# A two-layer graph network on 8 cores: pair 0's features and the value weights lead the load queues, and pair 0's values are made ahead of the product of the query and key weights

## The chip, the cores and the metric

One Trainium2 chip, 8 cores, each working on its own eighth of the batch with no exchange between them. The metric is the time on the device, in microseconds, of the slowest of the eight cores; the median over runs counts. TensorE is called PE here, its weight loads PEld, VectorE DVE, ScalarE ACT, GpSimd POOL and SyncE SP.

## What is computed

The batch is 64 graphs of 128 nodes with 256 features, with one 128x128 adjacency matrix for all. Two graph layers follow one another, each added to its input and normalised over the features:

```python
# layer 0 (Wq, Wk, Wv are 256x256)
q = einsum('bnd,ed->bne', x, Wq); k = einsum('bnd,ed->bne', x, Wk); v = einsum('bnd,ed->bne', x, Wv)
rel = adjacency.T * einsum('bnd,bmd->bnm', q, k)
rel = rel / norm(rel, axis=2)
x1  = layernorm(x + einsum('bnm,bmd->bnd', rel, v))
# layer 1: 8 heads of 32, masked softmax attention
q, k, v = split(x1 @ w_qkv)
attn = softmax(where(mask == 0, -inf, q @ k.T * 32**-0.5))
o = (attn @ v) @ w_proj + b_proj
out = layernorm(x1 + o + layernorm(o) * gamma + beta)
```

Since q k^T = x Wq^T Wk x^T, layer 0's queries and keys are never made: M = Wk^T Wq (or its transpose) is made once on each core, and u = M x^T takes the place of both.

## The kernel before

Each core has 8 graphs, handled as 4 **pairs** (S = 2 graphs each; PAIRS = 4). The 256 features are C = 2 chunks of 128 partitions. All arithmetic is fp32; an fp32 matmul stands in the profile as two records, so the four matmuls of a pair's values show as x8, and so do the four of M.

The order of the work is written out by hand, engine by engine, at the end of each engine's block. Nothing is reordered by a scheduler. Semaphores (`wait_ge`, `then_inc`) tie the engines together; eight PSUM banks are handed round by tables (`v0_bank`, `u_bank`, `m_bank` and others).

- **Loads.** SP issues, in this order: wq0 in two slices (`e` = 0, 1; 128 KB each), xT of pair 0 (256 KB), adj (64 KB), xT of pair 1, w_qkv (768 KB), then x and xT of the rest, the vectors and w_proj. ACT issues wk0 in two slices (L307) and then wv0T (256 KB, L308) in `load_weights`. Slice `e` of both wq0 and wk0 raises `wqk0_loaded[e]`.
- **PE**, order at L724 on: `warm_up` (6 bf16 matmuls of zeros, into bank 0), `make_m(e, a)` for e, a in (0,0), (0,1), (1,0), (1,1) (one matmul each; slice e = 0 begins both halves `a` of M, slice e = 1 ends them), `values0(0)` (needs xT of pair 0 and wv0T), `project_u(0)` (needs xT 0 and both halves of M taken out of PSUM), `project_u(1)`, `values0(1)`, `relations(0)` and so on. `make_m` stands from L582 on, `values0` from L591 on, `project_u` from L601 on. `product` (L563 to L567) issues all of the products, so they all stand at L566.
- **Taking results out of PSUM.** M's half 0 is copied to `m_sb` by DVE (L391) and half 1 by ACT (L312); the values of pair 0 are copied by DVE (L404) after M's half 0.
- **Banks.** M's halves lie in banks 1 and 2, the values of pair 0 in bank 3, u of pair 0 in bank 2, u of pair 1 in bank 1. None of these waits for another bank's release around the change.

In the profile the names stand without their numbers: wq_sb is wq0_sb, wk_sb is wk0_sb, v_sb is v0_sb, and xT_sb is any of the four pairs' tiles.

Of the kernel before, what the change touches and what calls it, by code (L numbers as in the profile page):

```python
# [10 lines left out]
def gnn_two_layer_kernel(nc, x, xT, adj, wq0, wk0, wv0T, w_qkv, w_proj, b_proj, gamma, beta, out):  # L11
# [18 lines left out]
    DMA = 16  # L30
# [4 lines left out]
    with ctx:  # L35
# [155 lines left out]
        @block.sync  # L191
        def _(sp):
            def on_rows(v, rows):
                return v.rearrange("(a n) -> a n", a=1).to_broadcast([rows, D])

            def load_x(p):
                sp.dma_start(act[p][:], x[p]).then_inc(x_loaded[p], DMA)

            def load_xT(p):
                sp.dma_start(xT_sb[p][:], xT[p]).then_inc(xT_loaded[p], DMA)  # L200


            for e in range(C):
                sp.dma_start(wq0_sb[:, e], wq0[:, e]).then_inc(wqk0_loaded[e], DMA)
            load_xT(0)
            sp.dma_start(adj_sb[:], adj).then_inc(adj_loaded, DMA)
            load_xT(1)
            sp.dma_start(wqkv_sb[:], w_qkv).then_inc(wqkv_loaded, DMA)
            load_x(0)
            load_xT(2)  # L210
            load_x(1)
            load_xT(3)
            sp.dma_start(gamma_bc[:], on_rows(gamma, 128)).then_inc(vectors_loaded, DMA)
            sp.dma_start(beta_bc[:], on_rows(beta, 128)).then_inc(vectors_loaded, DMA)
            load_x(2)
            sp.dma_start(wproj_sb[:], w_proj).then_inc(wproj_loaded, DMA)
            sp.dma_start(bias_rows[:], on_rows(b_proj, 2)).then_inc(bias_loaded, DMA)
            load_x(3)

            for p, s in ((0, 1), (0, 0), (1, 0), (1, 1), (2, 0), (2, 1), (3, 0), (3, 1)):  # L220
                sp.wait_ge(x2_done[p][s], 1)
                sp.dma_start(out[p][:, s], act[p][:, s]).then_inc(x2_stored, DMA)
            sp.wait_ge(x2_stored, DMA * PAIRS * S)
# [79 lines left out]
        @block.scalar  # L303
        def _(scalar):
            def load_weights():
                for e in range(C):
                    scalar.dma_start(wk0_sb[:, e], wk0[:, e]).then_inc(wqk0_loaded[e], DMA)  # L307
                scalar.dma_start(wv0T_sb[:], wv0T).then_inc(wv0T_loaded, DMA)  # L308

            def take_m(a):  # L310
                scalar.wait_ge(m_made[a], 1)
                nc.scalar.copy(m_sb[:, a], bank[m_bank[a]][:, 0:D]).then_inc(m_taken[a], 1)  # L312

            def take_v0(p):
                scalar.wait_ge(v0_made, p + 1)
                nc.scalar.copy(flat3(v0_sb[p][:]), bank[v0_bank[p]][:]).then_inc(v0_taken[p], 1)

            def take_u(p):
                scalar.wait_ge(u_made, p + 1)
                nc.scalar.copy(flat(u_sb[p][:]), bank[u_bank[p]][:]).then_inc(u_taken[p], 1)  # L320

            def sum_squares(p):
                scalar.wait_ge(relT_made, p + 1)
                for s in range(S):
                    relT = bank[relT_bank[p]][:, s * N:(s + 1) * N]
                    last = nc.scalar.activation(relT, relT, ACT.Square, accum_out=ssq[p][:, s:s + 1])  # L326
                last.then_inc(ssq_done, 1)

            def take_x1T(p):
                scalar.wait_ge(x1T_made, p + 1)  # L330
                nc.scalar.copy(flat(x1T_sb[p][:]), bank[x1T_bank[p]][:]).then_inc(x1T_taken[p], 1)

            def take_queries(p):
                scalar.wait_ge(q_made, p + 1)
                nc.scalar.copy(flat(qT[p][:]), bank[q_bank[p]][:]).then_inc(q_taken[p], 1)

            def take_keys(p):
                scalar.wait_ge(k_made, p + 1)
                nc.scalar.copy(flat(kT[p][:]), bank[k_bank[p]][:]).then_inc(k_taken[p], 1)

            def take_values(p):
                scalar.wait_ge(v1_made, p + 1)
                nc.scalar.copy(flat3(v1[p][:]), bank[v1_bank[p]][:]).then_inc(v1_taken[p], 1)

            def exps(p, r):

                scalar.wait_ge(max_done[r], p + 1)
                for j in range(J):
                    last = nc.scalar.activation(prob[p][:, r, j], bank[score_bank[p][r]][:, j * N:(j + 1) * N], ACT.Exp,  # L349
                                                bias=nmax[p][:, r, j:j + 1], scale=-1.0,  # L350
                                                accum_out=rsum[p][:, r, j:j + 1])
                last.then_inc(exp_done[r], 1)

            def take_pT(p, r):
                scalar.wait_ge(pT_made[r], p + 1)
                nc.scalar.copy(flat3(prob[p][:, r]), bank[pT_bank[p][r]][:]).then_inc(pT_taken[p][r], 1)  # L356

            def take_oT(p):
                scalar.wait_ge(oT_made, p + 1)
                nc.scalar.copy(flat(oT[p][:]), bank[oT_bank[p]][:]).then_inc(oT_taken[p], 1)  # L360

            def make_x2(p, s):

                scalar.wait_ge(rstd_done[2][s], p + 1)
                nc.scalar.activation(act[p][:, s], act[p][:, s], ACT.Identity, bias=offset[p][:, s:s + 1],
                                     scale=rstd[2][p][:, s:s + 1]).then_inc(x2_done[p][s], 1)

            load_weights()
            take_m(1); take_u(0); take_u(1); sum_squares(0); take_u(2); take_v0(1); take_v0(2); take_u(3)
            sum_squares(1); sum_squares(2); take_keys(0); take_queries(0); sum_squares(3); take_x1T(1); take_v0(3)  # L370
            exps(0, 0); take_keys(1); exps(0, 2); exps(0, 3); take_x1T(2); exps(0, 1); exps(1, 1); exps(1, 0)
            exps(1, 3); take_keys(2); take_pT(0, 3); take_pT(0, 0); exps(1, 2); exps(2, 1); take_queries(3)
            exps(2, 2); exps(2, 0); exps(2, 3); take_values(1); take_pT(1, 0); take_oT(0); take_pT(1, 3)
            take_pT(1, 2); take_pT(1, 1); exps(3, 0); exps(3, 3); exps(3, 1); exps(3, 2); take_pT(2, 0)
            take_values(2); take_pT(2, 3); take_pT(2, 2); make_x2(0, 1); take_oT(2); take_pT(3, 2); take_pT(3, 1)
            take_pT(3, 3); make_x2(0, 0); take_pT(3, 0); take_values(3); make_x2(1, 0); take_oT(3); make_x2(1, 1)
            make_x2(2, 0); make_x2(2, 1)

        @block.vector
        def _(dve):  # L380
            def zero():
                nc.vector.memset(zeros[:], 0.0).then_inc(zeros_ready, 1)
# [6 lines left out]
            def take_m(a):  # L389
                dve.wait_ge(m_made[a], 1)  # L390
                nc.vector.tensor_copy(m_sb[:, a], bank[m_bank[a]][:, 0:D]).then_inc(m_taken[a], 1)  # L391
# [10 lines left out]
            def take_v0(p):  # L402
                dve.wait_ge(v0_made, p + 1)
                nc.vector.tensor_copy(flat3(v0_sb[p][:]), bank[v0_bank[p]][:]).then_inc(v0_taken[p], 1)  # L404
# [5 lines left out]
            def mask_relations(p):  # L410
                dve.wait_ge(rel_made, p + 1)
                if p == 0:
                    dve.wait_ge(adj_loaded, DMA)
                nc.vector.tensor_tensor(relm[p][:], bank[rel_bank[p]][:, 0:S * N].rearrange("p (s n) -> p s n", s=S),  # L414
                                        adj_sb[:].unsqueeze(1).to_broadcast([N, S, N]), ALU.mult).then_inc(relm_done, 1)

            def add_layer0(p):

                dve.wait_ge(o0_made, p + 1)
                dve.wait_ge(rnorm_done, p + 1)  # L420
                dve.wait_ge(x_loaded[p], DMA)
                for s in range(S):
                    last = nc.vector.scalar_tensor_tensor(act[p][:, s], bank[o0_bank[p]][:, s * D:(s + 1) * D],
                                                          rnorm[p][:, s:s + 1], act[p][:, s], ALU.mult, ALU.add)
                last.then_inc(y0_done, 1)
# [102 lines left out]
                nc.vector.scalar_tensor_tensor(act[p][:, s], og[p][:, s], rstd[1][p][:, s:s + 1], act[p][:, s],  # L528
                                               ALU.mult, ALU.add).then_inc(y1_done[s], 1)

            zero(); take_m(0); take_v0(0); mask_relations(0); mask_relations(1); add_layer0(0); statistics0(0)
            mean_variance0(0); make_x1(0); mask_relations(2); make_mask(); take_x1T(0); split_bias()
            mask_relations(3); add_layer0(1); statistics0(1); mean_variance0(1); make_x1(1); add_layer0(2)
            maxes(0, 0); statistics0(2); maxes(0, 2); maxes(0, 1); mean_variance0(2); maxes(0, 3); make_x1(2)
# [21 lines left out]
        def _(pe):  # L556
# [164 lines left out]
                    last = nc.tensor.matmul(o, oT[p][:, s, c], wproj_sb[:, c], start=False, stop=(c == C - 1))  # L721
                last.then_inc(pr_made[s], 1)

            warm_up(); make_m(0, 0); make_m(0, 1); make_m(1, 0); make_m(1, 1); values0(0); project_u(0)  # L724
            project_u(1); values0(1); relations(0, (u_taken[1], 1)); relations(1); transpose_relations(0)
            layer0_out(0); values0(2); project_u(2, (ssq_done, 1)); project_u(3, (y0_done, 1))
            transpose_relations(1, (v0_taken[1], 1)); relations(2, (v0_taken[2], 1))
# [56 lines left out]
```

## Time and profile before

| | before |
|---|---|
| time, median of 3 runs | 91.99 us (91.43 to 92.92) |
| the profiled execution's own time | 90.75 us |
| its span (slowest core, core 5) | 89.0 us |
| spans of the eight cores | 85.7 to 89.0 us |
| PE busy | 78.2 us, 88% of the span |
| DVE, ACT, POOL busy | 57.5, 47.5, 42.8 us |
| mean granted TensorE clock of the cores | 0.937 to 0.986 |

The time is the span of the slowest core and what lies around it (90.75 - 89.0 = 1.75 us here). The granted clock is a share of full speed (2.4 GHz): 0.5 is the lower level (1.2 GHz), and 0.81 also occurs in these rows. A line of a timeline joins like instructions: where it starts, how long until the last has ended, the engine, the line in the kernel, the operation, what it writes and reads, how often, and in brackets how long the engine was idle before it and what ended that.

### The profile page before, as it was taken

Reading aid. Unit: us, or ns where it says so; the run is one execution under the profiler, and the core shown is the slowest. Engines: PE = TensorE matmul, PEld = TensorE weight load, DVE = VectorE, ACT = ScalarE, POOL = GpSimd, SP = SyncE. Lnnn points to the kernel's source line nnn. Section 1 sums busy time; section 2 is a strip of 40 time slices with the busy share of each in tenths; the row PEclk is TensorE's granted clock in tenths of the full one; section 3 lists DMA queues with packets and bytes.
Section 4 is the critical chain, followed back from the end, with each engine's and each line's share of the span. In section 5 each row is a group of like instructions: output and inputs, shape, how many; then the busy total and the mean of one; then the engine's idle time right before and its main releaser. Section 6 shows DMA issues by size and latency. Waiting matters only on the chain.

```text
span 89.0 us, 1886 instructions; the slowest of 8 cores (85.7 to 89.0 us)
## 1 busy us (share of the span) xinstructions
PE 78.2 (88%) x606; PEld 65.0 (73%) x606; DVE 57.5 (65%) x256; ACT 47.5 (53%) x185; POOL 42.8 (48%) x85
## 2 busy tenths in 40 slices
PE   4992999999999999999999999999999999967000
PEld 1470888988889887888888888878888888654000
DVE  1001110127308943899999999939899998698960
ACT  0501022020470225289999889998999757842020
POOL 5000000043208070006459399937885899887870
PEclk9999999988888899999999999999999999999975
DMA  1979999840000000000000000000000010121113
GB/s 19 274 143 336 302 305 172 203 163 0 0 7 0 0 0 0 0 4 4 7 0 0 0 0 0 0 7 4 0 11 4 0 59 0 59 66 59 59 59 118
DMA packets 3758, 5.44 MB, mean 61 GB/s; under 512 B 418, under 2 KB 2340, under 8 KB 3748
## 3 DMA queue, kind: packets, MB, share of 16 engines
q1 hardware_dynamic: 3316, 4.79, 18.4%
q10 hardware_dynamic: 432, 0.52, 2.5%
q8 instruction: 5, 0.08, 0.3%
q14 instruction: 5, 0.04, 0.2%
HBM read 4.26 MB, written 1.05 MB: 60 GB/s over the span
## 4 chain that ended last, share of the span: by engine, by line
PE 80%; DMA 8%; DVE 4%; issue 1%; POOL 1%; ACTq 1%; POOLq 1%; ACT 1%
PE bank L566 46%; PE bank L692 9%; DMA wv0T_sb<-wv0T 8%; PE bank L721 7%; PE bank L684 5%; PE bank L706 5%; PE bank L636 4%; PE bank L646 2%; PE bank L719 2%; PE bank L628 1%; DVE stats L443 1%; DVE act L528 1%; ACTq L307 1%; DVE og L520 1%; POOLq L35 1%
## 5 line engine op out<-in xcount | busy, mean ns | idle before, releaser
L349 ACT ACTIVATE prob<-bank,nmax 128x128 f32<-128x128 f32 x64 | 22.7, 409 | 0.4 <-DVE nmax L487 0.4
L291 POOL TENSOR_TENSOR prob<-prob,rinv 128x512 f32<-128x512 f32 x14 | 14.9, 1082 | 5.6 <-DVE rinv L493 5.5
L487 DVE CUSTOM_DVE_ANT_0 bank<-bank,mask_sb 128x128 f32<-128x128 f32 x64 | 16.3, 320 | 1.7 <-PE bank L684 1.7
L349 ACT ACTIVATION_READ_ACCUMULATOR prob<-bank,nmax 128x1 f32 x64 | 15.9, 248 | 0.0
L566 PE MATMUL bank<-x1T_sb,wqkv_sb 128*128 128x256 f32 x64 | 15.0, 387 | 0.0
L566 PEld LDWEIGHTS bank<-x1T_sb,wqkv_sb 128*128 128x128 f32 x64 | 12.2, 195 | 1.6
L247 POOL TENSOR_TENSOR rnorm<-ssq,mhalf_c 128x2 f32<-128x2 f32 x4 | 3.1, 776 | 21.1 <-ACT bank L326 21.1
L258 POOL TENSOR_TENSOR rstd<-var_eps,mhalf_c 128x1 f32<-128x1 f32 (+1 forms) x20 | 11.9, 596 | 1.6
L255 POOL TENSOR_TENSOR var_eps<-mean_var,eps_c 128x1 f32<-128x1 f32 (+1 forms) x20 | 4.0, 202 | 13.8 <-DVE mean_var L436 12.5
L566 PE MATMUL bank<-wv0T_sb,xT_sb 128*128 128x256 f32 x32 | 8.0, 396 | 1.6 <-DMA wv0T_sb<-wv0T 1.6
L692 PE MATMUL bank<-ident,prob 128*128 128x128 f32 x64 | 8.9, 277 | 0.0
L487 DVE DVE_READ_ACCUMULATOR2_ANT nmax<- 128x1 f32 x64 | 8.9, 138 | 0.0
L320 ACT COPY u_sb<-bank 128x512 f32<-128x512 f32 x4 | 2.3, 586 | 11.2 <-PE bank L566 11.2
L566 PEld LDWEIGHTS bank<-wv0T_sb,xT_sb 128*128 128x128 f32 x32 | 6.2, 198 | 2.9 <-DMA xT_sb<-xT 2.1
L692 PEld LDWEIGHTS bank<-ident,prob 128*128 128x128 f32 x64 | 7.1, 141 | 1.5 <-issue 0.6
L721 PE MATMUL bank<-wproj_sb,oT 128*128 128x256 f32 x32 | 8.1, 379 | 0.0
L566 PE MATMUL bank<-xT_sb,m_sb 128*128 128x256 f32 x32 | 8.0, 408 | 0.0
L356 ACT COPY prob<-bank 128x512 f32<-128x512 f32 x13 | 7.2, 604 | 1.2 <-PE bank L692 1.2
L414 DVE TENSOR_TENSOR relm<-bank,adj_sb 128x256 f32<-128x256 f32 x4 | 1.7, 420 | 9.4 <-PE bank L566 9.4
L566 PE MATMUL bank<-wqkv_sb,x1T_sb 128*128 128x256 f32 x32 | 7.7, 382 | 0.0
L566 PEld LDWEIGHTS bank<-xT_sb,m_sb 128*128 128x128 f32 x32 | 6.6, 206 | 1.1
L451 DVE TENSOR_SCALAR act<-act,mean_var,rstd 128x256 f32<-128x256 f32 x10 | 4.7, 506 | 3.1 <-POOL rstd L258 3.0
(68 smaller groups left out, 135.7 us busy)
## 6 DMA issues: line engine op xcount, KB each, us to landing
xT_sb<-xT SPq DMA_DIRECT2D x4, 256.0 KB, 8.0
act<-x SPq DMA_DIRECT2D x4, 256.0 KB, 9.7
out<-act SPq DMA_DIRECT2D x8, 128.0 KB, 1.7
wqkv_sb<-w_qkv SPq DMA_DIRECT2D x1, 768.0 KB, 9.1
wk_sb<-wk ACTq DMA_DIRECT2D x2, 128.0 KB, 2.7
wq_sb<-wq SPq DMA_DIRECT2D x2, 128.0 KB, 3.0
wv0T_sb<-wv0T ACTq DMA_DIRECT2D x1, 256.0 KB, 7.1
wproj_sb<-w_proj SPq DMA_DIRECT2D x1, 256.0 KB, 10.7
```

The source lines that it names most:

```text
L255: nc.gpsimd.tensor_tensor(var_eps[i][p][:, graphs], mean_var[i][p][:, graphs, 1], eps_c[:, graphs], ALU.add).then_inc(var_eps_done, 1)
L258: nc.gpsimd.tensor_tensor(rstd[i][p][:, graphs], var_eps[i][p][:, graphs], mhalf_c[:, graphs], ALU.pow).then_inc(rstd_done_, 1)
L291: nc.gpsimd.tensor_tensor(prob[p][:, r], prob[p][:, r], rinv[p][:, r].unsqueeze(2).to_broadcast([N, J, N]), ALU.mult).then_inc(prob_done[p ...
L349: last = nc.scalar.activation(prob[p][:, r, j], bank[score_bank[p][r]][:, j * N:(j + 1) * N], ACT.Exp, bias=nmax[p][:, r, j:j + 1], scale= ...
L356: nc.scalar.copy(flat3(prob[p][:, r]), bank[pT_bank[p][r]][:]).then_inc(pT_taken[p][r], 1)
L451: return nc.vector.tensor_scalar(act[p][:, s], act[p][:, s], mean_var[i][p][:, s, 0:1], rstd[i][p][:, s:s + 1], ALU.subtract, ALU.mult)
L487: last = nc.vector.tensor_tensor_reduce(out=score, in0=score, in1=mask_sb[:], scale=1.0, scalar=LARGEST, op0=ALU.add, op1=ALU.min, accum_o ...
L566: last = nc.tensor.matmul(out_, l, r, start=(c == 0), stop=(c == C - 1))
L684: last = nc.tensor.matmul(bank[score_bank[p][r]][:, j * N:(j + 1) * N], qT[p][rows, c, s], kT[p][rows, c, s], start=True, stop=True)
L692: last = nc.tensor.transpose(bank[pT_bank[p][r]][:, j * N:(j + 1) * N], prob[p][:, r, j], ident[:])
L706: last = nc.tensor.matmul(bank[oT_bank[p]][HD * r:HD * (r + 1), j * N:(j + 1) * N], v1[p][:, s, h * HD:(h + 1) * HD], prob[p][:, r, j], st ...
L721: last = nc.tensor.matmul(o, oT[p][:, s, c], wproj_sb[:, c], start=False, stop=(c == C - 1))
```

## The change

On SP's load queue, xT of pair 0 is issued ahead of wq0's two slices, and xT of pair 1 ahead of adj. On ACT's, wv0T is issued ahead of wk0's two slices. On PE, `values0(0)` stands ahead of the four `make_m`, and on DVE `take_v0(0)` ahead of `take_m(0)`. No instruction is added or removed.

```diff
@@ sync
+            load_xT(0)
             for e in range(C):
                 sp.dma_start(wq0_sb[:, e], wq0[:, e]).then_inc(wqk0_loaded[e], DMA)
-            load_xT(0)
+            load_xT(1)
             sp.dma_start(adj_sb[:], adj).then_inc(adj_loaded, DMA)
-            load_xT(1)
             sp.dma_start(wqkv_sb[:], w_qkv).then_inc(wqkv_loaded, DMA)
@@ scalar
             def load_weights():
+                scalar.dma_start(wv0T_sb[:], wv0T).then_inc(wv0T_loaded, DMA)
                 for e in range(C):
                     scalar.dma_start(wk0_sb[:, e], wk0[:, e]).then_inc(wqk0_loaded[e], DMA)
-                scalar.dma_start(wv0T_sb[:], wv0T).then_inc(wv0T_loaded, DMA)
@@ vector
-            zero(); take_m(0); take_v0(0); mask_relations(0); ...
+            zero(); take_v0(0); take_m(0); mask_relations(0); ...
@@ tensor
-            warm_up(); make_m(0, 0); make_m(0, 1); make_m(1, 0); make_m(1, 1); values0(0); project_u(0)
+            warm_up(); values0(0); make_m(0, 0); make_m(0, 1); make_m(1, 0); make_m(1, 1); project_u(0)
```

The instructions of PE at the start of the program, before (-) and after (+); L586 is M, L566 with wv0T_sb is the values, L566 with m_sb is u:

```order
 L580 MATMUL bank<-zeros 128x512 x6
+L566 MATMUL bank<-wv0T_sb,xT_sb 128x256 x4
 L586 MATMUL bank<-wk_sb,wq_sb 128x256 x4
-L566 MATMUL bank<-wv0T_sb,xT_sb 128x256 x4
 L566 MATMUL bank<-xT_sb,m_sb 128x256 x8
 L566 MATMUL bank<-wv0T_sb,xT_sb 128x256 x4
```

The four matmuls of the values have moved from behind M to ahead of it, so that M now stands directly ahead of u, which reads M's copy.

The first loads that SP issues, before (-) and after (+):

```order
-L204 DMA wq_sb<-wq 128x256 x2
 L200 DMA xT_sb<-xT 128x512
-L206 DMA adj_sb<-adj 128x128
+L205 DMA wq_sb<-wq 128x256 x2
 L200 DMA xT_sb<-xT 128x512
+L207 DMA adj_sb<-adj 128x128
 L208 DMA wqkv_sb<-w_qkv 128x1536
```

The weights have moved behind pair 0's features. The first 512 KB of this queue are the same three tiles in another order, and all that follows keeps its place but adj, which changes with xT of pair 1. ACT's queue changes in the same way.

## Rows read from the trace of the kernel before

**Rows 1.** Cores: span and mean granted clock.
```profile
core 2: 88.6 us, clock 0.941
core 4: 88.5 us, clock 0.937
core 5: 89.0 us, clock 0.948
core 7: 85.7 us, clock 0.986
```

**Rows 2.** Chain that ended last, core 5: start us, us, what.
```profile
1.64 7.09 DMA wv0T_sb<-wv0T
8.72 0.14 issue
8.86 9.12 PE bank L566 x48
...
77.71 1.05 PE bank L706 x32
```

**Rows 3.** Timeline of PE, core 5, 0 to 14 us.
```profile
1.18 2.74 PE L580 MATMUL bank<-zeros 128*128 128x512 bf16 x6 [1.18 <-DVE zeros L382]
3.71 3.53 PE L586 MATMUL bank<-wk_sb,wq_sb 128*128 128x256 f32 x8
8.86 1.96 PE L566 MATMUL bank<-wv0T_sb,xT_sb 128*128 128x256 f32 x8 [1.61 <-DMA wv0T_sb<-wv0T]
10.66 3.62 PE L566 MATMUL bank<-xT_sb,m_sb 128*128 128x256 f32 x16
```

**Rows 4.** Loads of core 5 by window of issue: tile, queue, KB, us to landing.
```profile
wq_sb<-wq SPq DMA_DIRECT2D x2, 128.0 KB, 3.0
xT_sb<-xT SPq DMA_DIRECT2D x1, 256.0 KB, 6.9
wv0T_sb<-wv0T ACTq DMA_DIRECT2D x1, 256.0 KB, 7.1
adj_sb<-adj SPq DMA_DIRECT2D x1, 64.0 KB, 6.8
xT_sb<-xT SPq DMA_DIRECT2D x1, 256.0 KB, 7.0
```

**Rows 5.** Timeline of SP's issues, core 5.
```profile
0.73 0.85 SPq L204 DMA_DIRECT2D wq_sb<-wq  x2
1.63 0.42 SPq L200 DMA_DIRECT2D xT_sb<-xT  x1
2.10 0.43 SPq L206 DMA_DIRECT2D adj_sb<-adj  x1
2.57 0.43 SPq L200 DMA_DIRECT2D xT_sb<-xT  x1
```

**Rows 6.** Timeline of ACT and DVE, core 5: M's half 1 copied, first use of adj.
```profile
7.28 0.37 ACT L312 COPY m_sb<-bank 128x256 f32<-128x256 f32 x1 [3.88 <-PE bank L586]
16.95 0.43 DVE L414 TENSOR_TENSOR relm<-bank,adj_sb 128x256 f32<-128x256 f32 x1 [5.40 <-PE bank L566]
```

**Rows 7.** Timeline of PE, core 2: the values and u at a lower clock.
```profile
8.38 3.43 PE L566 MATMUL bank<-wv0T_sb,xT_sb 128*128 128x256 f32 x8 [1.93 <-DMA wv0T_sb<-wv0T]
11.60 3.89 PE L566 MATMUL bank<-xT_sb,m_sb 128*128 128x256 f32 x16
```

**Rows 8.** Stretch of core 2: us, PE, PEld, DVE, ACT, POOL, granted clock, DMA, GB/s.
```profile
9.00:10.00 1.00, 1.00 (x4) 0.78 (x3) 0.00 (x0) 0.00 (x0) 0.00 (x0) 0.50 0.96 311
```

**Rows 9.** Timeline of PE, core 0: M's second slice.
```profile
5.68 1.13 PE L586 MATMUL bank<-wk_sb,wq_sb 128*128 128x256 f32 x4 [0.50 <-DMA wq_sb<-wq]
```

**Rows 10.** Timeline of PE, core 3: the longest wait for the values' loads.
```profile
9.31 1.97 PE L566 MATMUL bank<-wv0T_sb,xT_sb 128*128 128x256 f32 x8 [3.54 <-DMA wv0T_sb<-wv0T]
```

**Rows 11.** Stretches of core 5 (columns as rows 8).
```profile
20.00:30.00 10.00, 10.00 (x52) 8.83 (x51) 5.44 (x15) 2.83 (x9) 3.24 (x5) 0.81 0.01 2
30.00:79.00 49.00, 48.72 (x476) 41.16 (x474) 42.99 (x216) 39.13 (x166) 31.51 (x53) 0.99 0.03 10
```

More of the change, by code:

```diff
@@ L529, in add_layer1 @@
                                                ALU.mult, ALU.add).then_inc(y1_done[s], 1)
-            zero(); take_m(0); take_v0(0); mask_relations(0); mask_relations(1); add_layer0(0); statistics0(0)
+            zero(); take_v0(0); take_m(0); mask_relations(0); mask_relations(1); add_layer0(0); statistics0(0)
             mean_variance0(0); make_x1(0); mask_relations(2); make_mask(); take_x1T(0); split_bias()
```

## The prediction, made before the changed kernel ran

> **What bounds the kernel now.** I read the cores first: they end between 85.7 and 89.0 us [rows 1], and core 5 sets the time. Its chain that ended last says by what [rows 2]: it begins with the load of wv0T, issued at 1.64 and landed 7.09 us later, at 8.73; PE takes the values up at 8.86, and from there the chain is PE's own work, one matmul behind another, up to 78.76, where the last pair's tail on ACT, DVE and POOL begins. PE is busy for 48.72 of the 49 us from 30 to 79 [rows 11] and for all of the 10 us before. So there are three parts: a head that ends when a load lands (8.73), a body that PE fills (some 70 us), and a tail (some 10 us). This change touches the head alone. The instant to watch is the one at which PE starts u of pair 0: 10.66 on core 5 [rows 3]. From there on both kernels have the same instructions in the same order, so what u's start moves by, the end moves by, if the clock grants the same.
>
> In the head PE does M early (3.71 to 7.24), while the values' operands are on their way, then is idle for 1.61 us, then makes the values [rows 3]. M hides fully behind the load; the values don't, they stand between the landing and u: 10.66 - 8.73 = 1.93 us.
>
> **The loads.** Both kernels need the same 1 MB before u: wq0, wk0, xT 0 and wv0T, one half on each queue. Before, the weights of M, 512 KB, had landed by 4.2 us (second slice issued at about 1.16 [rows 5] and some 3.0 us to landing [rows 4]), and the other 512 KB at 8.53 (xT 0, 1.63 + 6.9) and 8.73 (wv0T). Tiles of SP's queue land in the order of their issue: xT 0 at 8.5, adj at 2.10 + 6.8 = 8.9, xT 1 at 2.57 + 7.0 = 9.6 [rows 4, 5]. After the change the same bytes stand ahead in each queue when the second slice of M's weights ends as stood ahead when xT 0 and wv0T ended, and that slice is issued as third DMA of its queue, where xT 0 was. So I expect:
> - xT 0 and wv0T land where M's weights did, at 4.2 on core 5 (5.5 on core 0, whose second slice let PE go at 5.68 [rows 9]).
> - M's last slice lands where wv0T did, at 8.73.
> - M's first slice lands before that by the time that 128 KB on each queue take. From the rows: adj, 64 KB, landed 0.4 us behind xT 0, and xT 1, 256 KB, another 0.7 behind adj. 128 KB thus take something between 0.35 and 0.8 us; on the other side stands the first half of the load, where 512 KB took 4.5 us (4.2 to 8.73), which gives 1.1 us for a slice pair. I take 0.75, with 0 (both slices at once) and 1.1 as ends.
>
> A figure of the Trainium skill bears on this step. DMA: Bandwidth & Descriptors, section "Queues, rings and completion order", says that SP and ACT each own one ring on the same 16 DMA engines, that descriptors start in ring order, and that a load is finished only with the slowest of its engines, so that completion isn't first in, first out. The landings above kept their order, but by that rule one lagging engine may hold both slices of M back to the same moment. It is the case of the lower end, 0, and the third rival below gives its price from rows.
>
> **The sum for u's start, core 5.**
> - Values: from 4.2 + 0.14 = 4.34 (the 0.14 is the issue step of [rows 2]). They take 1.96 us at full clock; M's x8 at this very place took 3.53 [rows 3], which I take. They end at 7.87, hidden, if the first slice isn't there sooner.
> - M's first two matmuls: first slice at 8.73 - 0.75 = 7.98, start at 8.12. Four matmuls of this shape took 10.66 - 8.86 = 1.80 us from first start to the next group's start, so two take 0.90: until 9.02. The second slice (8.87) is there by then.
> - M's last two: until 9.92; the last one's results are out 0.16 later (8.86 + 1.96 = 10.82 against 10.66 [rows 3]): 10.08.
> - ACT's copy of M's half 1, now on the path: 0.04 to react (7.24 to 7.28) and 0.37 [rows 3, 6]: 10.49. DVE's copy of half 0 follows the third matmul and is done sooner. The values' copy on DVE, ahead of it now, is over by then.
> - PE reacts in about 0.04: u starts at 10.53.
>
> That is 0.13 us before 10.66. With the slices 1.1 us apart, M's end waits for the second (8.87 + 0.90 + 0.16 + 0.41 + 0.04 = 10.38): a gain of 0.28. With both slices at once it is 8.87 + 1.80 + 0.61 = 11.28: a loss of 0.62. In words: four matmuls of values leave the path (1.80), two to three and a half of M's come onto it, with their drain (0.16) and a copy (0.41) that used to be hidden. It is an exchange of nearly equal pieces.
>
> **Edits that cost nothing.** adj behind xT 1: it lands at about 9.6 in place of 8.9, and its first reader on DVE starts at 16.95 [rows 6]. xT 1 in its place is read 1.8 us after u 0's start, at 12.4, and had landed at 9.6. Were that cover gone, adj's delay would cost at most the 0.7 by which it moves. From w_qkv on nothing moves in the queues. PSUM banks don't meet (M in 1 and 2, values in 3).
>
> **The clock.** The rows show two levels around here. On core 2 PE was idle for 1.93 us behind M, and then ran at a granted clock of 0.50, which is 1.2 GHz [rows 7, 8]: the values took 3.43 us there, not 1.96, and u 3.89, not 3.62, together 1.74 us. Core 3 was idle for 3.54 us and then made the values in 1.97 us [rows 10], so that idle time alone doesn't decide it. After the change PE is idle between warm-up and values (3.92 to 4.34 on core 5), then, if the values run fast, up to 8.12. The last idle stretch before the dense work gets shorter on most cores (values end later than M did, the first slice comes before wv0T did), which speaks for fewer drops; a new early gap, where M used to follow the warm-up without one, speaks for a later rise.
>
> **Forecast.** The profiled execution would go from 90.75 to 90.6. The runs' median is 1.24 above that execution, and I keep that distance: 91.99 - 0.13, so 91.9 us.
>
> **Rivals.**
> - *Relief of the clock, faster.* Where a core that drops to 1.2 GHz for the values sets the time, shorter idle time gives up to 1.74 us back. The unprofiled runs' 1.24 us over the profiled one could be such cores. Against it: in this profile cores 5 and 4 are as late without any such drop; they spend a long stretch at 0.81 (core 5 from 20 to 30 us [rows 11]), while core 7 with a mean of 0.986 ended 3.3 us earlier [rows 1]. Price: 91.99 - 1.24 - 0.13 = 90.6. Chance 0.17.
> - *The early gap costs the clock, slower.* M now stands on the path, and anything that keeps PE at 1.2 GHz there is paid in full. M's four matmuls cost 3.43 and not 1.80: 8.12 + 3.43 + 0.61 = 12.2, u starts 1.6 us late, and u itself takes 0.27 more (core 2's figure) to 1.8 (16 records at the rate of the values' 3.43 for 8 would be 6.9 in place of 3.62; half of that excess). That makes 93.8 to 95.4 if it strikes the slowest core, and less, about 93, if it strikes one that has a microsecond or two to spare, as core 7 has (85.7 [rows 1]). A milder form: where the first 512 KB land at 5.5 and the values run slow, they end at 9.2 and M starts late by 1.7. It decides from the point at which PE is still, or again, at 0.50 when M's first slice lands, on a core within 1.5 us of the slowest. The Trainium skill's TensorE: Matmul & The Clock Gate, section "What's actually happening", has the throttled level as the default that activity releases; by that rule the gap after the warm-up speaks against this change, and core 3's row shows that a gap need not cost anything. Chance 0.20, of it 0.09 beyond 2%.
> - *Both slices land together, or the leading tiles slow all.* M in full behind the landing: +0.62, 92.6. It would show as no pause inside M. Core 3 waited for wv0T till 9.3 [rows 10] and core 0 had its second slice only at 5.5 [rows 9], so the landing is soft by some tenths too. Chance 0.15.
> - *The order of issue doesn't decide the landing:* the values' operands land hardly before M's weights. Then values and M both follow 8.7: 8.87 + 1.80 + 1.80 + 0.61 = 13.1, 2.4 us late, 94.4. Against it: M's weights, first in their queues, landed 4.5 us before the rest. Chance 0.02.
> - *The forecast,* within some 0.5 us of no change: 0.46, its own range 91.4 to 92.4.
>
> **Range and chances.** The relief case reaches to 90.6, the mild clock cases and the joint landing to 93.1; beyond lie about 2 in 10. By these cases it is faster by over 2% (under 90.15) with 0.07, slower by over 2% (over 93.83) with 0.11, and within 2%, about what a measurement of this kernel can tell from no change, with 0.82.
>
> **What would show it.** Right: the values start at 4.3 to 5.7 on all cores, M's last slice lands at 8.0 to 9.3, u starts within 0.3 us of its old start, a wait of ACT for M followed at once by the copy, and then PE's. Wrong: u's start later by over 0.6 us (joint landing, or M's x8 taking over 2 us, with 0.50 granted: the clock), or a first landing well behind 5.5. If the time falls by a microsecond while u's start on a fast core stays, it is the relief of the clock on cores such as 2.

## The result and the profile after

| | before | after |
|---|---|---|
| time, median of 21 runs each | 91.88 us | 92.99 us |
| ratio of the two, with its 95% interval | | 1.0124 (1.0091 to 1.0158) |
| profiled execution: its time, its span | 90.75, 89.0 us | 92.99, 91.2 us |
| spans of the cores | 85.7 to 89.0 us | 88.0 to 91.2 us |
| PE busy | 78.2 us, 88% | 78.8 us, 86% |

The change made the kernel 1.2% slower, clear of the noise by its interval; no change was forecast (91.9 us, range 91.4 to 92.4). A ratio counts only executions in which neither die (cores 0 to 3, 4 to 7) is over 1% longer than the other at a lower clock and which lie within 1.5% of the fastest; medians count all. The cores of the changed kernel, which answer to [rows 1]:

```profile
core 2: 88.4 us, clock 0.947
core 4: 88.0 us, clock 0.949
core 5: 89.0 us, clock 0.956
core 7: 91.2 us, clock 0.957
```

Core 7, the fastest before, is the slowest now. The chain that ended last on it, against [rows 2]:

```profile
0.72 5.72 DMA wv0T_sb<-wv0T
6.58 3.75 PE bank L566 x8
10.33 2.77 PE bank L586 x8
13.64 7.74 PE bank L566 x40
```

The chain still begins with wv0T, but then it runs through the values and M, and nowhere through M's own weights: it is PE that M waits for. PE's timeline on four cores tells the rest (L566 with wv0T_sb is the values, L586 is M, L566 with m_sb is u; [rows 3] and [rows 7] are the like of before). Core 7:

```profile
1.18 2.74 PE L580 MATMUL bank<-zeros 128*128 128x512 bf16 x6 [1.18 <-DVE zeros L382]
6.58 3.75 PE L566 MATMUL bank<-wv0T_sb,xT_sb 128*128 128x256 f32 x8 [2.66 <-DMA wv0T_sb<-wv0T]
10.12 2.96 PE L586 MATMUL bank<-wk_sb,wq_sb 128*128 128x256 f32 x8
13.64 3.69 PE L566 MATMUL bank<-xT_sb,m_sb 128*128 128x256 f32 x16 [0.56 <-ACT m_sb L312]
```

Core 5:

```profile
4.87 3.75 PE L566 MATMUL bank<-wv0T_sb,xT_sb 128*128 128x256 f32 x8 [0.95 <-DMA wv0T_sb<-wv0T]
8.42 2.63 PE L586 MATMUL bank<-wk_sb,wq_sb 128*128 128x256 f32 x8
11.61 3.69 PE L566 MATMUL bank<-xT_sb,m_sb 128*128 128x256 f32 x16 [0.55 <-ACT m_sb L312]
```

Core 2, and core 4:

```profile
4.29 2.90 PE L566 MATMUL bank<-wv0T_sb,xT_sb 128*128 128x256 f32 x8 [0.37 <-DMA wv0T_sb<-wv0T]
7.02 1.03 PE L586 MATMUL bank<-wk_sb,wq_sb 128*128 128x256 f32 x4
8.33 1.13 PE L586 MATMUL bank<-wk_sb,wq_sb 128*128 128x256 f32 x4 [0.29 <-DMA wk_sb<-wk]
```

```profile
6.04 1.97 PE L566 MATMUL bank<-wv0T_sb,xT_sb 128*128 128x256 f32 x8 [2.12 <-DMA wv0T_sb<-wv0T]
```

Three things stand in these rows. The values' operands land anywhere from 4.1 to 6.7 us (values at 4.29 to 6.79 over the eight cores), with a pattern: in each pair of neighbours (0 and 1, 2 and 3, 4 and 5, 6 and 7) one core starts the values at 4.3 to 4.9 and the other at 6.0 to 6.8. The values then take 3.57 to 3.75 us on six of the eight cores, twice the 1.97 of core 4: PE is at half its rate, although the granted clock of these first microseconds is given as 1.00. And M starts when the values end, at 7.0 to 10.2 us. That M waits for its own first slice, as forecast, happens on none of them; only core 2 waits, for the second.

u of pair 0 starts at 10.0 to 13.6 us (mean over the cores 11.53), where it had started at 9.8 to 12.3 (mean 10.68). The latest is now core 7's, 13.64. Before it was core 6's:

```profile
9.52 2.95 PE L566 MATMUL bank<-wv0T_sb,xT_sb 128*128 128x256 f32 x8 [2.29 <-DMA wv0T_sb<-wv0T]
12.26 4.36 PE L566 MATMUL bank<-xT_sb,m_sb 128*128 128x256 f32 x16
```

From u's start to the core's end it is 75.7 us wherever the clock stays up: before, core 7 started u at 10.04 and ended at 85.7 [rows 1]; in the further profile of the changed kernel shown below, 13.97 and 89.7 on one core, 9.00 and 84.7 on another. Where the clock stays up, then, the latest of the eight heads decides.

In these two profiles the head is only half of it. From u's start to the end it is 77.1 us on average before (75.7 to 78.4) and 77.9 after (77.4 to 78.4), because most cores spend a stretch at a granted clock of 0.81. Before, core 5 set the time with u at 10.66 and such a stretch [rows 11], not core 6 with its 12.26. The mean span rose by 1.6 us, 0.85 of it the head and 0.8 the clock. That the head is enough for a loss of 1% is shown by run 4 below, where no core has that stretch.

The loads of core 7 by window of issue, the leading tiles and then M's weights, against [rows 4]:

```profile
wv0T_sb<-wv0T ACTq DMA_DIRECT2D x1, 256.0 KB, 5.7
xT_sb<-xT SPq DMA_DIRECT2D x1, 256.0 KB, 5.5
...
wk_sb<-wk ACTq DMA_DIRECT2D x2, 128.0 KB, 6.3
wq_sb<-wq SPq DMA_DIRECT2D x1, 128.0 KB, 6.0
```

Issued at 0.72, wv0T lands at 6.4. wq0's second slice lands at some 1.6 + 6.0 = 7.6, and wk0's two take 6.3 on median, the slower one 7.0. M's weights are there by 8.7 at the latest, as forecast, while PE is still at the values until 10.1.

### The profile page after: what moved, and what is told of

It reads as the page before. It is cut to its first block, busy times and chain, and to the rows that moved or that the text cites. A ratio compares the mean times of both kernels' runs of the same rounds, so it can differ in the third digit from the quotient of the medians.

```text
span 91.2 us, 1886 instructions; the slowest of 8 cores (88.0 to 91.2 us)
## 1 busy us (share of the span) xinstructions
PE 78.8 (86%) x606; PEld 65.2 (71%) x606; DVE 57.8 (63%) x256; ACT 47.5 (52%) x185; POOL 42.8 (47%) x85
## 3 DMA queue, kind: packets, MB, share of 16 engines
HBM read 4.26 MB, written 1.05 MB: 58 GB/s over the span
## 4 chain that ended last, share of the span: by engine, by line
PE 82%; DMA 6%; DVE 4%; issue 1%; ACT 1%; POOL 1%; POOLq 1%
PE bank L566 46%; PE bank L692 9%; PE bank L721 7%; DMA wv0T_sb<-wv0T 6%; PE bank L684 5%; PE bank L706 4%; PE bank L636 4%; PE bank L586 3%; PE bank L646 2%; PE bank L719 1%; DVE stats L443 1%; DVE act L528 1%; PE bank L628 1%; DVE og L520 1%; POOLq L35 1%
## 5 line engine op out<-in xcount | busy, mean ns | idle before, releaser
L566 PE MATMUL bank<-x1T_sb,wqkv_sb 128*128 128x256 f32 x64 | 14.6, 379 | 0.0
L566 PEld LDWEIGHTS bank<-x1T_sb,wqkv_sb 128*128 128x128 f32 x64 | 11.9, 190 | 1.5
L566 PE MATMUL bank<-wv0T_sb,xT_sb 128*128 128x256 f32 x32 | 10.0, 468 | 2.7 <-DMA wv0T_sb<-wv0T 2.7
L566 PEld LDWEIGHTS bank<-wv0T_sb,xT_sb 128*128 128x128 f32 x32 | 7.4, 236 | 4.8 <-DMA xT_sb<-xT 3.5
L566 PE MATMUL bank<-xT_sb,m_sb 128*128 128x256 f32 x32 | 8.0, 408 | 0.6 <-ACT m_sb L312 0.6
L566 PEld LDWEIGHTS bank<-xT_sb,m_sb 128*128 128x128 f32 x32 | 6.5, 206 | 1.9 <-issue 0.9
L566 PE MATMUL bank<-wqkv_sb,x1T_sb 128*128 128x256 f32 x32 | 7.7, 382 | 0.0
```

What stands on the lines that cost most here:

```text
L566: last = nc.tensor.matmul(out_, l, r, start=(c == 0), stop=(c == C - 1))
```

## The experiments

Each run is timed beside the kernel before on the same chip; ratios are to it. The kernel before takes 90.1 us in these runs, 1.8 less than in those of the result, with higher granted clocks; no profile of it was taken there. In runs 1, 2, 3 and 6 the ratios rest on only two executions of the kernel before (88.36 and 89.58 us), against a median of 90.08 over all 17, so they stand about 1% high, and the medians are given beside them. Where 0.81 did take hold of a core it lasted to the end and made 100 to 104 us of any kernel; the last section counts these.

**1. The load queues alone.** PE and DVE keep the order of before.

```diff
-            warm_up(); values0(0); make_m(0, 0); make_m(0, 1); make_m(1, 0); make_m(1, 1); project_u(0)
+            warm_up(); make_m(0, 0); make_m(0, 1); make_m(1, 0); make_m(1, 1); values0(0); project_u(0)
-            zero(); take_v0(0); take_m(0); ...
+            zero(); take_m(0); take_v0(0); ...
```

> The changed load queues alone, with PE and DVE in the order of before (M, then values). Theory A (the loss is that PE finds nothing to do behind its warm-up, so that the first real work runs at about half rate and ends late): PE is idle from 3.9 to about 8 us, M and the values run at half rate for most of their 16 records, u starts at 13 to 14 us on the slower cores, ratio to before 1.02 to 1.03. Theory B (only the exchange of work on the path counts: M and a copy in place of the values, at full rate): u starts at about 11.6 us, ratio about 1.01.

Measured: ratio 1.0264 (1.0007 to 1.052), median 91.5 us. PE's timeline on core 4:

```profile
8.17 3.78 PE L586 MATMUL bank<-wk_sb,wq_sb 128*128 128x256 f32 x8 [4.25 <-DMA wq_sb<-wq]
11.74 2.55 PE L566 MATMUL bank<-wv0T_sb,xT_sb 128*128 128x256 f32 x8
14.13 3.19 PE L566 MATMUL bank<-xT_sb,m_sb 128*128 128x256 f32 x14
```

The median of before is 90.08 us, 1.6% less. u starts at 11.1 to 14.1 us, 12.50 on average; Theory B had 11.6. M at half rate after the wait (3.46 to 3.78 on all cores) is Theory A, though the values behind it are back near full rate (1.89 to 2.67), sooner than A said. The time fits both theories: its interval holds 1.01 as well as 1.03. One of the six runs took 102.84 us.

**2. The order alone.** The queues of before, values ahead of M on PE and DVE (the last two hunks of the change only).

> The changed order of PE and DVE alone, with the load queues of before. Values wait for wv0T until about 8.7 us, though M's weights are there at 4.2. Theory A: idle for nearly 5 us, then the values at half rate (3.5 us), M behind them in 1.8 to 2.6, the copy: u at about 15 us, ratio 1.035 to 1.05. Theory B: 8.87 + 1.80 + 1.80 + 0.6 = 13.1 us, 2.4 us late, ratio 1.025.

Measured: ratio 1.0523 (1.0405 to 1.0642), median 93.64 us, 4.0% over 90.08; one of the six runs took 103.97 us. Core 2:

```profile
9.18 3.75 PE L566 MATMUL bank<-wv0T_sb,xT_sb 128*128 128x256 f32 x8 [5.26 <-DMA wv0T_sb<-wv0T]
12.72 2.83 PE L586 MATMUL bank<-wk_sb,wq_sb 128*128 128x256 f32 x8
```

u starts at 14.3 to 16.1, on average 15.17, where Theory A said about 15 and Theory B 13.1. The values take 3.75 us on every core. The granted clock of core 2 reads 0.50 from 8 to 12 us, the lower level of 1.2 GHz (stretch, length, PE busy, granted clock, DMA share, GB/s):

```profile
8.00:12.00 4.00, 2.82 (x7) 0.50 0.99 305
```

Cores 0 and 3 read 0.50 in that stretch too; the other five read 1.00 and are no faster.

By the medians the order alone costs 3.6 us, the queues alone 1.4, and both together 1.0 (run 4). The new order needs the new queues. That the queues alone cost more than the whole change is not shown by the times (the intervals overlap), but u's start points that way (12.50 on average against 11.53 and 11.43).

**3. PE kept busy until the values' operands land.** The changed kernel with `WARM_UP = 12` in place of 6.

> The changed kernel with 12 warm-up matmuls in place of 6, so that PE works on until the values' operands land. Theory A: the values' x8 take about 2.0 us in place of the 3.6 to 3.75 that seven cores show, M starts by 8 us and u on average at 10.6 in place of 11.5; ratio to before about 1.00. Theory B: u no earlier than in the changed kernel, ratio 1.01; or, if the extra matmuls all run at half rate, they end at 6.7 and block values that could start at 4.3: ratio 1.01 to 1.02.

Measured: 101.7 to 102.0 us in six runs, ratio 1.1452 (1.1359 to 1.1545). The total is the opposite of what either theory said, but the head does what Theory A said. Core 5 and its stretches:

```profile
6.63 1.97 PE L566 MATMUL bank<-wv0T_sb,xT_sb 128*128 128x256 f32 x8 [1.02 <-DMA wv0T_sb<-wv0T]
8.43 1.89 PE L586 MATMUL bank<-wk_sb,wq_sb 128*128 128x256 f32 x8
10.88 4.40 PE L566 MATMUL bank<-xT_sb,m_sb 128*128 128x256 f32 x16 [0.55 <-ACT m_sb L312]
```

```profile
8.00:12.00 4.00, 3.45 (x16) 2.72 (x15) 1.12 (x2) 0.37 (x1) 0.00 (x0) 0.96 1.01 325
12.00:80.00 68.00, 68.00 (x473) 57.99 (x472) 42.94 (x210) 39.96 (x171) 29.38 (x41) 0.81 0.11 26
```

The values run at full rate on all cores (1.89 to 2.15), u starts at 9.8 to 10.9, on average at 10.41: 1.1 us earlier than in the changed kernel. The cores whose operands land late (values at 6.6) now lose nothing to a low clock. Then the granted clock falls to 0.81 at about 11 us on all eight cores and stays there, which costs some 13 us.

**4. The changed kernel once more** (no edit), beside the others.

> The changed kernel once more, beside the others of this group. Theory A (idle PE behind the warm-up, then the values at half rate, M behind them): ratio to before 1.01 to 1.03, u on average at 11.3 to 11.7 us, values x8 in 3.5 us or more on most cores. A rival by which the loss was a longer stretch at 0.81 of the clock, and not the start of u: u at 11.5 us, but a ratio that goes with the length of that stretch, about 1.00 where it is absent.

Measured: ratio 1.0106 (1.0062 to 1.015), median 91.2 us against 90.16; three of its twelve runs took over 100 us. Two of its cores, 5 and 6, neighbours of different pairs:

```profile
7.18 3.75 PE L566 MATMUL bank<-wv0T_sb,xT_sb 128*128 128x256 f32 x8 [3.26 <-DMA wv0T_sb<-wv0T]
10.72 2.69 PE L586 MATMUL bank<-wk_sb,wq_sb 128*128 128x256 f32 x8
13.97 1.32 PE L566 MATMUL bank<-xT_sb,m_sb 128*128 128x256 f32 x5 [0.55 <-ACT m_sb L312]
```

```profile
4.76 1.96 PE L566 MATMUL bank<-wv0T_sb,xT_sb 128*128 128x256 f32 x8 [0.84 <-DMA wv0T_sb<-wv0T]
6.56 1.89 PE L586 MATMUL bank<-wk_sb,wq_sb 128*128 128x256 f32 x8
9.00 3.69 PE L566 MATMUL bank<-xT_sb,m_sb 128*128 128x256 f32 x16 [0.55 <-ACT m_sb L312]
```

Core 6, with early loads and full rate, starts u at 9.00, sooner than any core before, and ends at 84.7. Core 5, with late loads and half rate, starts it at 13.97 and ends at 89.7. In this profile core 5's clock is 1.00 from 16 to 80 us, u's start and the end lie 75.7 to 75.8 us apart on all eight cores, and the ratio is that of the result within its interval: the rival by which the loss came only from a longer 0.81 falls.

**5. Do the loads behind delay the leading ones?**

```diff
             for e in range(C):
                 sp.dma_start(wq0_sb[:, e], wq0[:, e]).then_inc(wqk0_loaded[e], DMA)
+            sp.wait_ge(xT_loaded[0], DMA)
             load_xT(1)
```

> The changed kernel, but SP waits for xT of pair 0 before it issues xT of pair 1, adj and all behind them. If the loads behind take bandwidth from the leading ones (theory C): xT 0, wv0T land at 4 us on all cores and not up to 6.5, M's last slice by 7 in place of 7.9 to 8.7, values start 1 us earlier, ratio to before 0.99 to 1.00. If they land by their own pace: landings as in the changed kernel (4.1 to 6.5), ratio 1.01 to 1.02.

Measured: ratio 1.0103 (1.0051 to 1.0156), as without the wait; two of six runs took over 101 us. Core 6, and the values of its neighbour, core 7 (the line numbers are one higher here):

```profile
6.34 3.75 PE L567 MATMUL bank<-wv0T_sb,xT_sb 128*128 128x256 f32 x8 [2.42 <-DMA wv0T_sb<-wv0T]
9.88 2.93 PE L587 MATMUL bank<-wk_sb,wq_sb 128*128 128x256 f32 x8
13.37 1.97 PE L567 MATMUL bank<-xT_sb,m_sb 128*128 128x256 f32 x8 [0.55 <-ACT m_sb L313]
```

```profile
4.42 2.10 PE L567 MATMUL bank<-wv0T_sb,xT_sb 128*128 128x256 f32 x8 [0.51 <-DMA wv0T_sb<-wv0T]
```

With nothing behind it but M's weights, the leading load still lands late on one core of each pair (values at 6.0 to 6.4 against 4.4 to 4.8). The core's own trailing loads are not what makes it late; that a neighbour's loads are is a reading of the pattern, and no run here shows it.

**6. Filling the gap of the kernel before**: six bf16 matmuls of zeros between M and the values.

```diff
+            def fill(count):
+                for _ in range(count):
+                    nc.tensor.matmul(bank[warm_up_bank][:], zeros[:, 0:128], zeros[:], start=True, stop=True)
-            ... make_m(1, 1); values0(0); project_u(0)
+            ... make_m(1, 1); fill(6); values0(0); project_u(0)
```

> The kernel before with 6 more bf16 matmuls of zeros between M and the values, where PE is idle for 1.3 to 3.5 us. Theory A (gaps ahead of the values cost clock): no core makes the values at half rate as cores 2 and 6 did, ratio 0.985 to 0.995. Theory B (clock drops there aren't what sets the slowest core): ratio 1.00, or up to 1.01 where the added work blocks values whose loads have landed.

Measured: median 88.56 us against 90.08, 1.7% less. The ratio is 0.9955 (0.9886 to 1.0025); it rests on the two executions of before named above and by itself shows no gain. What speaks for one is the slowest core: of the 44 runs of the kernel before in these experiments, 43 have a core at 87.3 us or more, of the twelve with the fill one. That those cores of before dropped their clock for the values, as cores 2 and 6 did in the first profile, is inferred, not seen. With the fill the values take 1.89 to 1.97 us on all eight cores, for instance core 2, the one of [rows 7]:

```profile
6.99 1.46 PE L584 MATMUL bank<-zeros 128*128 128x512 bf16 x6
8.76 1.97 PE L566 MATMUL bank<-wv0T_sb,xT_sb 128*128 128x256 f32 x8 [0.31 <-DMA wv0T_sb<-wv0T]
10.56 3.62 PE L566 MATMUL bank<-xT_sb,m_sb 128*128 128x256 f32 x16
```

**7. and 8. More warm-up ahead of the kernel before**: `WARM_UP = 12`, then `WARM_UP = 9`.

> The kernel before with 12 warm-up matmuls in place of 6, to see what made the changed kernel with 12 spend its whole body at 0.81. If the length of the early dense work alone does it: 0.81 from about 11 us to the end, 101 to 102 us. If it took the changed order: no such stretch, M ends at 6 to 8 us, the values at full rate behind wv0T, ratio 0.98 to 1.00.

> The kernel before with 9 warm-up matmuls. Theory A: as with 12, M's second half and the values at full rate on nearly all cores, u at 10.0 to 10.8 us, 88.5 us, ratio 0.98 to 0.985, and ahead of the changed kernel with 9 by 0 to 1%. Rival: 9 aren't enough, some cores still drop to 1.2 GHz for the values, ratio 0.99 to 1.00.

Measured: ratios 0.9816 (0.9761 to 0.9871) and 0.984 (0.9794 to 0.9886), medians 88.54 and 88.52 us; the values at full rate on all cores (1.89 to 1.97) and M nearly so (1.89 to 2.32), u at 9.9 to 10.8 with 12 and at 9.7 to 11.5 with 9. Both beat both kernels, but for one run of four with 12 (100.68 us) and one of seven with 9 (100.47).

At full rate in both, the two orders are level: with 12 warm-ups u starts on average at 10.30 us in the order of before and at 10.41 in the changed one, the latest at 10.81 and 10.89.

**9. The hold and the fill together**, on the kernel before: `sp.wait_ge(wqk0_loaded[1], 2 * DMA)` ahead of adj, and `fill(6)`.

> The kernel before with the 6 filling matmuls between M and the values, and with SP waiting for M's last slice before it issues adj and all behind it. Theory C: xT 0 and wv0T land 0.5 to 1.5 us sooner than 8.0 to 9.6, u starts at 9.3 to 10 in place of 10.6, ratio 0.97 to 0.98. If trailing loads don't compete: as before_fill6 (88.6 us, u at 10.6), or worse where w_qkv or x comes too late.

Measured: ratio 0.9827 (0.9765 to 0.9889), median 88.9 us against 90.16. The ratio stands on a broader footing than that of run 6, and confirms that the kernel with the fill is faster; by the medians the hold adds nothing to it (1.4% less than before, and 1.7% with the fill alone). The profiled execution was the slowest of the six, 91.58 us (wv0T landed at 10.4 on core 7). On cores 0 to 3 the values start at 8.1 to 8.7 there, against 8.6 to 8.8 in run 6, less than the 0.5 to 1.5 us expected. Whether trailing loads cost anything in the order of before stays open.

**10. The changed kernel with 9 warm-ups.**

> The changed kernel with 9 warm-up matmuls in place of 6. Theory A: PE's rate rises before the values on most cores, values x8 in about 2.0 to 3 us, u on average at 10.4 to 10.9 us and nowhere over 12.5; the idle microsecond or so that is left on the cores whose loads land late keeps the body at full clock, so that the ratio to before is 0.98 to 0.995. If any early work in this order brings 0.81 for the whole body, as with 12: 101 to 102 us.

Measured: six of seven runs at 101 to 102 us, with two to four cores at 0.82, always in whole pairs of neighbours; the seventh 90.42. No ratio can be given. The head is better than in the changed kernel (u on average 10.66 against 11.43 in run 4), but two late cores still made the values at 3.72 and 3.75 and started u at 12.4 and 12.5: the mend is partial, and it brings the 0.81 nearly as often as 12 do.

**11. The kernel before with 12 warm-ups and the fill.**

> The kernel before with 12 warm-up matmuls and 6 filling ones between M and the values, so that PE has hardly an idle stretch from 1.2 us on. Theory D (work without a pause from the start, in any order, brings 0.81 for the body): 101 to 102 us in most or all runs. If it was the changed order that brought it: 88.5 us as with 12 warm-ups alone or with 6 fillers alone.

Measured: three of four runs at 101 to 103 us, again in pairs of cores at 0.82; the fourth 88.94. Theory D holds so far: with PE at work from 1.2 us on with hardly a pause, the 0.81 comes in the order of before too.

## Why the prediction was wrong

- **"M hides fully behind the load; the values don't", and the exchange of nearly equal pieces: right.** At full rate the orders differ by 0.11 us on average (runs 3 and 7, on two chips), where the sum gave 0.13 the other way. From M's start to u's start it is 1.89 + 0.55 = 2.44 us; the sum had 1.80 + 0.61 = 2.41.
- **Where the loads land: half right.** M's last slice landed where wv0T had, at 7.3 to 8.7. But "xT 0 and wv0T land where M's weights did, at 4.2 (5.5 on core 0)" holds for one core of each pair; the other's came at 5.9 to 6.7, and at 7.0 in run 4. Before, M's weights, the first 512 KB, had landed by 5.7 on every core (core 0 the last); that the same amount takes up to a microsecond longer in the new order was not foreseen, and no run shows why. I took one core's 4.2 for the sum, and the time is that of the slowest.
- **"They end at 7.87, hidden": this is the step that failed.** The half rate was in the sum (3.53 taken, 3.57 to 3.75 found), but only with the early landing. With the late one it is 6.58 + 3.54 = 10.12 at which M starts on core 7, not 8.12. A second term failed with it: M was put at full rate, 2.41 us from its start to u's, and took 3.52 there (M's x8 in 2.96). The 2.00 and the 1.11 make up u's start at 13.64 in place of 10.53. Before, M could run at half rate from 3.71 and still end 1.6 us ahead of wv0T [rows 3]: its slack hid the slow clock. The change put a start that is up to 3 us later ahead of the same slow clock, and the slack was gone on five of eight cores, where M follows the values without a wait after 8.3 us or later.
- **The rival "the early gap costs the clock" was the case, in its milder form.** Its price, M late by 1.7, looks near the 2.0 of core 7 but does not follow from its own figures: 5.5 + 0.14 + 3.53 is 9.17, 1.05 behind 8.12. The rest came from a landing at 6.4, which no row had shown. That 93 us is what was measured is in part luck, as M's own slow rate and the stretch at 0.81 added to it. The chance of 0.20 was still low: a late landing was known from core 0 [rows 9], the half rate from M's own row, and with eight cores it needed just one that has both. Core 4 of the changed kernel was idle for 2.12 us and yet ran at full rate, as core 3 did before [rows 10]: a gap doesn't decide by itself. Its length may go with the odds: the first group behind a gap of 1.9 to 5.3 us ran at half rate on all eight cores in runs 1 and 2, behind one of 0.4 to 2.9 us in the profile of the changed kernel on six. With 12 warm-ups no core ran the values at half rate (1.89 to 2.15). The Trainium skill's TensorE: Matmul & The Clock Gate, section "What's actually happening", has the throttled level as the default and activity as what releases it; by that rule more work ahead of the values speaks for a full rate. Run 3 agrees: 1.89 to 2.15 us behind twelve warm-ups, where it was up to 3.75 behind six.
- **Relief of the clock: the mechanism is real, the change wasn't its cure.** Runs 7 and 8 gave back 1.6 us with the values at full rate on every core, run 6 as much by its median. In the changed kernel the idle stretch only moved to the front.
- **The joint landing** of both slices wasn't seen to bind; on core 2 M paused for its second slice by 0.29. That the order of issue doesn't decide the landing is excluded.

## What to carry to other kernels

Where the start of a kernel hides work behind a load, ask at what clock rate that work runs and how much slack it has, and ask it of the core whose load lands last, not of the slowest core in one profile. Here work that could start on a small first slice was worth more at the front than work that needed everything at once, because it was done at the slow rate while nothing waited for it. Filling a waiting TensorE with a few idle matmuls just ahead of the critical group gave 1.7% here (by the medians, and by the ratio together with the hold), and none of those 18 runs fell to 0.81; more warm-up gave as much but had it in two runs of 11, and with nearly all of the pauses filled three runs of four had it.

## What was not expected of the hardware

- The granted clock of 0.81 for a whole body. In the experiments none of 44 runs of the kernel before had it, none of 12 with the fill and none of 6 with hold and fill; one of 7 and one of 4 with 9 and 12 warm-ups; one of 6 each with the queues or the order alone; three of 12 of the changed kernel and two of 6 with its hold; three of 4 with 12 warm-ups and the fill; six of 7 and six of 6 of the changed kernel with 9 and 12. It struck whole pairs of neighbouring cores (all eight in run 3), in the profiles from about 11 us on, and cost 11 to 14 us of span: core 5 in run 3 went from 12 to 80 us at 0.81. It came most often where PE worked with the fewest pauses in its first ten microseconds, but that is not all, as runs 1 and 2 have long pauses and had it once each. Why, no run here shows. It is also a cost of the change that the 1.2% leaves out: five of 18 runs with and without the hold, where the kernel before had none in 27 on the same chip. In the result none of the changed kernel's 21 runs had it.
- In the profiles of the result the same 0.81 came and went within a run: core 5 before [rows 11], and core 7 after, with 0.88 on average from 16 to 32 us and 1.00 from there to 80.
- PE's first microseconds run at half rate while the granted clock is given as 1.00: M's x8 in 3.53 on core 5 before [rows 3], the values' in 3.75 on core 7 after, against 1.89 to 1.97 at full rate. In run 2 the same 3.75 stands beside a reading of 0.50 on three cores and of 1.00 on five. The length of a known group is the better witness there.
